# Feed-forward: the quantised product becomes bf16 integers on ScalarE ahead of its transposes, and is copied out in two pieces instead of three

## What was changed

ScalarE reads the rounded tile from `inter` (f32) in one activation of 1408 columns, takes MAGIC off and writes the integers to a new bf16 tile `q8`. TensorE transposes `q8` in place of `inter`, so the transposed blocks are bf16 in PSUM, eight to a bank; ScalarE copies them out in pieces of 8 and 3 blocks where there were 4, 4 and 3. `inter` is free for the tile after next once `q8` is written. On ScalarE's stream the new activation stands between the first and the second `gate` of a step.

```diff
+    q8 = arena.tensor("q8", [P, 2, IPAD], BF16)
...
-    T8 = [(0, 4), (4, 8), (8, IT)]
+    T8 = [(0, 8), (8, IT)]
+
+    def t8_bank(t, ring, p):
+        return banks[4 + (len(T8) * ring + p) % 2][:, :].bitcast(BF16)
...
+            def integers(t, ring):
+                act.wait_ge(s_v8, t + 1)
+                wait(act, s_t8, len(T8) * (t - 1))
+                act.activation(q8[:, ring, :], inter[:, ring, :], ACT.Copy, bias=-MAGIC).then_inc(s_q8, 1)
+
             def quantised(t, ring):
                 wait(act, s_down, t - 1)
                 for p, (a, b) in enumerate(T8):
-                    act.wait_ge(s_t8, 3 * t + p + 1)
+                    act.wait_ge(s_t8, len(T8) * t + p + 1)
                     act.activation(q8_t[:, ring, a:b, :].rearrange("p i n -> p (i n)"),
-                                   banks[4 + (3 * ring + p) % 2][:, 0:(b - a) * P], ACT.Copy, bias=-MAGIC).then_inc(s_q8t, 1)
+                                   t8_bank(t, ring, p)[:, 0:(b - a) * P], ACT.Copy).then_inc(s_q8t, 1)
...
+            integers(0, 0)
             quantised(0, 0)
 
             def step(t, ring):
                 tanh(t, ring)
                 gate_scale(t + 2, ring)
                 gate(t + 2, ring, 0)
+                integers(t + 1, 1 - ring)
                 gate(t + 2, ring, 1)
                 quantised(t + 1, 1 - ring)
                 gate(t + 2, ring, 2)
 
             steps(act, step)
             tanh(TILES - 2, 0)
+            integers(TILES - 1, 1)
             quantised(TILES - 1, 1)
...
             def up_gate(t, ring, c):
                 at, n = CHUNKS[c]
                 dve.wait_ge(s_relu, NC * t + c + 1)
-                wait(dve, s_t8, len(T8) * (t - 1))
+                wait(dve, s_q8, t - 1)
...
             def transpose_8(t, ring, pieces=range(len(T8))):
-                pe.wait_ge(s_v8, t + 1)
+                pe.wait_ge(s_q8, t + 1)
                 for p in pieces:
                     a, b = T8[p]
-                    wait(pe, s_q8t, 3 * t + p - 1)
+                    wait(pe, s_q8t, len(T8) * t + p - 1)
                     for i in range(a, b):
-                        last = pe.transpose(banks[4 + (3 * ring + p) % 2][:, (i - a) * P:(i - a + 1) * P],
-                                            inter[:, ring, i * P:(i + 1) * P], ident)
+                        last = pe.transpose(t8_bank(t, ring, p)[:, (i - a) * P:(i - a + 1) * P],
+                                            q8[:, ring, i * P:(i + 1) * P], ident_bf[:, :])
                     last.then_inc(s_t8, 1)
...
             def step(t, ring):
                 gate_up(t + 2, ring, 0)
                 gate_up(t + 2, ring, 1)
-                transpose_8(t + 1, 1 - ring, (0, 1))
+                transpose_8(t + 1, 1 - ring, (0,))
                 gate_up(t + 2, ring, 2, (0,))
-                transpose_8(t + 1, 1 - ring, (2,))
+                transpose_8(t + 1, 1 - ring, (1,))
                 gate_up(t + 2, ring, 2, (1,))
```

More of the change, by code:

```diff
@@ L1129, in ffn @@
         sem(n) for n in ("s_tx", "s_xq", "s_tgate", "s_gu", "s_relu", "s_ug", "s_inter"))
-    s_v8, s_t8, s_q8t, s_down, s_chalf, s_th, s_th1, s_g, s_mul, s_res = (
-        sem(n) for n in ("s_v8", "s_t8", "s_q8t", "s_down", "s_chalf", "s_th", "s_th1", "s_g", "s_mul", "s_res"))
+    s_v8, s_q8, s_t8, s_q8t, s_down, s_chalf, s_th, s_th1, s_g, s_mul, s_res = (
+        sem(n) for n in ("s_v8", "s_q8", "s_t8", "s_q8t", "s_down", "s_chalf", "s_th", "s_th1", "s_g", "s_mul", "s_res"))
     W_TR = [(m, i) for m in range(3) for i in range(IT)]
     DOWN = 2 * IT
-    T8 = [(0, 4), (4, 8), (8, IT)]
+    T8 = [(0, 8), (8, IT)]
+    def t8_bank(t, ring, p):
+        return banks[4 + (len(T8) * ring + p) % 2][:, :].bitcast(BF16)
     def weight_bank(k):
```

## The computation

```python
def int8_quant(x):
    gamma = jnp.max(jnp.abs(x), axis=-1, keepdims=True)
    x_q = jnp.clip(jnp.round(x * 127.0 / (gamma + EPS)), -128, 127)
    return x_q * gamma / 127.0
...
xq = int4_quant(x)
gate = bitlinear(xq, w_gate, s_gate)
up = bitlinear(xq, w_up, s_up)
gate = jnp.square(jax.nn.relu(gate))
inter = int8_quant(up * gate)
return bitlinear(inter, w_down, s_down)
```

## The kernel as it stood

| what | value |
|---|---|
| time, median of 3 runs | 1620.86 us (1619.33 to 1622.2) |
| span of the profiled execution | 1620.4 us |
| busy over the span: PE, DVE, ACT, POOL | 94%, 76%, 63%, 55% |
| stretch 1480 to 1600 us (steady feed-forward): PE, DVE, ACT, POOL busy | 119.31, 100.36, 58.16, 81.44 us of 120 |
| granted TensorE clock there | 1.00 |
| one step of the loop there | about 8.6 us |

### One profiled run, no edit

One profiled execution on the slowest core, in us unless ns is written; L12 is line 12 of the kernel. 1 busy time (PEld: TensorE's weight loads), 2 busy tenths in 40 slices (PEclk: granted clock), 3 DMA queues, 4 the chain that ended last, 5 costly groups with the idle time before them and its releaser, 6 DMA issues. The chain is left out here.

```text
span 1620.4 us, 27755 instructions
## 1 busy us (share of the span) xinstructions
PE 1517.6 (94%) x7754; PEld 1208.0 (75%) x7770; DVE 1225.8 (76%) x2052; ACT 1015.2 (63%) x2590; POOL 893.4 (55%) x698
## 2 busy tenths in 40 slices
PE   5899999999999999999999999999999999869997
PEld 4778787877777778878787877777778778655553
DVE  6777777787777778777777787777778777776886
ACT  4666667666666666666666666666666666554443
POOL 4555555465555555555555465555555555244775
PEclk9999999999999999999999999999999999989998
DMA  6001010111010010102010111010010101520322
GB/s 208 20 21 49 27 49 26 36 33 41 26 49 26 24 44 19 55 19 100 26 49 26 36 34 41 26 49 26 27 41 19 55 19 36 209 95 27 108 96 95
DMA packets 82292, 81.51 MB, mean 50 GB/s; under 512 B 5008, under 2 KB 58256, under 8 KB 82128
## 3 DMA queue, kind: packets, MB, share of 16 engines
q1 hardware_dynamic: 82256, 81.09, 15.4%
HBM read 70.58 MB, written 10.49 MB: 50 GB/s over the span
## 5 line engine op out<-in xcount | busy, mean ns | idle before, releaser
L1027 POOL TENSOR_TENSOR prob<-prob,rinv 128x512 f32<-128x512 f32 x128 | 133.8, 1045 | 324.5 <-DVE rinv L792 324.5
L440 PE MATMUL bank<-xn_hi,w_hi 128*128 (+1 forms) x768 | 306.0, 398 | 3.9 <-DVE rot_a L760 2.4
L440 PE MATMUL bank<-xn_lo,w_hi 128*128 (+1 forms) x768 | 301.1, 392 | 0.0
L440 PE MATMUL bank<-xn_hi,w_lo 128*128 (+1 forms) x768 | 300.9, 392 | 0.0
L1018 POOL TENSOR_TENSOR q_lo<-rot_a,q_hi 128x512 fp32r<-128x512 f32 x128 | 173.9, 1359 | 190.8 <-ACT q_hi L589 190.8
L1005 POOL TENSOR_TENSOR rot_b<-rot_b,cos_sin 128x512 f32<-128x512 f32 x160 | 214.2, 1339 | 5.8 <-ACT rot_b L575 5.8
L542 PE MATMUL bank<-wo_hi,o_hi 128*128 128x512 f32 x512 | 211.5, 413 | 1.4 <-DVE o_lo L886 1.4
L767 DVE TENSOR_TENSOR rot_a<-rot_a,rot_b 128x512 f32<-128x512 f32 x160 | 197.7, 1236 | 17.0 <-POOL rot_b L1005 16.0
L589 ACT ACTIVATE q_hi<-rot_a 128x512 fp32r<-128x512 f32 x128 | 80.5, 629 | 206.4 <-DVE rot_a L767 206.4
L668 ACT ACTIVATE pt_hi<-pt 128x512 fp32r<-128x512 f32 x128 | 81.0, 633 | 194.3 <-DVE pt L907 190.9
L542 PE MATMUL bank<-wo_hi,o_lo 128*128 128x512 f32 x512 | 201.4, 393 | 0.0
(11 more groups left out here) (124 smaller groups left out, 3415.5 us busy)
## 6 DMA issues: line engine op xcount, KB each, us to landing
raw<-in_L_attn_wq_dram SPq DMA_DIRECT2D x64, 256.0 KB, 2.7
raw<-in_L_attn_wo_dram SPq DMA_DIRECT2D x64, 256.0 KB, 3.1
raw<-in_L_attn_wk_dram SPq DMA_DIRECT2D x16, 256.0 KB, 2.6
raw<-in_L_attn_wv_dram SPq DMA_DIRECT2D x16, 256.0 KB, 2.5
xt<-in_L_attn_x_dram SPq DMA_DIRECT2D x16, 256.0 KB, 4.1
attention_scratch<-acc SPq DMA_DIRECT2D x16, 256.0 KB, 2.9
x_in<-in_L_attn_x_dram SPq DMA_DIRECT2D x16, 256.0 KB, 2.7
att_in<-attention_scratch SPq DMA_DIRECT2D x16, 256.0 KB, 3.0
```

The costliest lines, as they stand in the source:

```text
L440: last = pe.matmul(bank[:, :], w[:, c, k, :], rhs, start=(k == 0 and i == 0), stop=(k == KT - 1 and i == 2))
L1027: pool.tensor_tensor(cur, cur, over_keys(rinv[:, j % 2, :]), ALU.mult).then_inc(s_prob, 1)
```

## A guess before measuring

A loop across the engines was to set the steady step: 1.4 + 3.05 + 5.0 us, so 9.5 against 8.6, +12.5 us over 14 steps; with about +1.5 for start and tail, 1635 us, range 1627 to 1648.

## Measured

The edit cost 0.77% of the run time.

The kernel became slower: 1634.56 us (median of four runs, 1632.62 to 1635.65) against 1621.53 us for the kernel before on the same chip. The ratio is 1.0077, 95% interval 1.0064 to 1.0089, or 13.0 us. The profiled execution of after took 1632.62 us, its span is 1630.8 us, against 1620.4 us before. The two profiled executions so differ by 10.4 us, less than the medians: the one of after was the fastest of its four runs.

The account below looks back on a forecast made before the run.

Parts of the forecast that it names:

- It loses more than TensorE's transposes save, and the step is a loop: Steady feed-forward: TensorE's work falls 0.63 us a step, the activation adds 1.4, and a loop across engines sets 9.5 us.
- the slack: Between the end of rounding on VectorE and TensorE's transposes: 0.4 us, hiding 0.4 of the activation's 1.4 us.
- The activation's length: New ScalarE activation of 1408 columns between rounding and transposes: about 1.3 us, 1.4 with its semaphore.
- the step that failed: After the activation: ScalarE's second gate 0.69, copies 1.5 and third gate set the loop; TensorE needs only 0.5 + 0.65 + 0.2 + 0.65.
- Start and tail: Outside the steady steps: an activation added each and a few transposes lost, about +1.5 us.
- the steady steps: Steady feed-forward: 9.5 us a step against 8.6, over 14 steps +12.5 us.
- The other side: Rounding comes early enough to hide the activation; TensorE sets the step, 16 tiles save 0.63 us each, about 1611; faster 0.08.

## Review

### Why the prediction was right, and where it was not

The prediction was 1635 us, range 1627 to 1648, against 1621 before: the new activation would cost more than the shorter bf16 transposes save. Measured were 1634.56 us.

**The main cause.** The change puts an activation of 1.38 us between the rounding on VectorE and the transposes on TensorE, on a path that had 0.4 us to spare, and so turns a step that TensorE set (8.59 us) into a loop over VectorE, ScalarE, TensorE and GpSimd (9.29 us). With the activation cut to 128 columns (0.31 us) and all waits left as they are, the kernel took 1617.9 us instead of 1634.6. With it left out, and the bf16 transposes and the two copies kept, it took 1616.7. The step was 8.30 us both times, so an activation of 0.31 us costs nothing in the step, its hand-over included. The whole activation costs 17.8 us, 16.7 of them by its length beyond 128 columns, and the shorter transposes and copies return 4.7 us of it against the 1621.4 us of before.

**It loses more than TensorE's transposes save, and the step is a loop.** Forecast and borne out: the slack hides a part of the activation (the step grows by 0.99 us, from 8.30 without it to 9.29, for an activation of 1.38), and TensorE stood 1.16 us a step, released by the activation, at a granted clock that stayed 1.00 in the steady stretch.

**The activation's length.** Forecast about 1.3 us from the copies of 512 and 384 columns; it took 1.38 us. The Trainium skill, page "ScalarE: Activation LUTs", section "What ACT_TABLE_LOAD costs", gives 186 ns and 0.833 ns a column for an activation with immediate scale and bias; by it 1408 columns are an estimate of 1.36 us, and 1024 columns 1.04 us. The trace agrees, with 1.38 and 1.02 us.

**Which branch sets the loop: the step that failed.** Behind the activation the loop has two branches up to the third relu (the inner columns are worked in three chunks, and ScalarE takes relu of each): on ScalarE the second relu and the two copies, on TensorE the transposes and the third chunk's products. The prediction took ScalarE's to be the longer, about 2.2 us, and said that TensorE needs only 2.0 in the meantime. It is the other way round. With the copies cut to 128 columns the step stayed at 9.29 us and the kernel at 1632.9 us, so TensorE's branch alone holds the step. With the transposes freed from the activation the step fell to 8.81 us and the kernel to 1625.3 us; there ScalarE's branch alone takes 1.75 us, where TensorE's takes 2.25 in the kernel after. TensorE's was sized too short by a start 0.12 us behind the activation and transposes of 0.62 + 0.17 us instead of 0.5 + 0.2. ScalarE's was sized too long, because neighbouring activations overlap: the second relu begins at 1513.60 us while the activation ends at 1513.70, and the 1.75 us hold four such overlaps of about 0.1 us. A third way, from the first transposes on TensorE to the copies on ScalarE, was not in the prediction; in the trace it is as long as TensorE's branch to 0.1 us and carries the chain in 3 of 13 steps. The Trainium skill, page "ScalarE: Activation LUTs", section "What ACT_TABLE_LOAD costs", puts the overlap of activations back to back at about 93 ns. The trace agrees, with 0.10 us.

**The sizes.** The step was forecast at 9.5 us and is 9.29: the way from the end of the activation through the third relu was put at 3.05 us and is 2.83 (1513.70 to 1516.53). Start and tail were forecast at +1.5 us and are +2.7, of which 0.9 is the last down product, at a granted clock of 0.50 instead of 0.62 on average. The errors have opposite signs: the steady steps, forecast at +12.5 us over 14, are +9.1 over 13 in the traces, and start and tail make up 1.2 of the 3.4 us between them. The traces so place 11.9 us where 14 was forecast, and the medians lie 13.0 us apart. That 1635 us came within half a microsecond of 1634.56 is partly luck, then; the runs of after alone spread from 1632.6 to 1635.7. That the time is higher, and by this order, follows from the mechanism.

**The other side.** The time if the activation had been hidden was put at 1611 us, with 0.63 us saved in each tile by the bf16 transposes. Even with no activation at all the kernel took 1616.7 us and the step was 8.30 us, 0.29 less than before. By the trace of that run the transposes do save 0.62 us, but TensorE then waits 0.1 to 0.2 us for VectorE, whose multiplication of the first chunk (`up_gate`) has to free the banks, and the first products behind that wait take 0.81 us instead of 0.65. This takes back about 0.3 us. The wait and its cause were read from the trace and not tested.

### What to carry to other kernels

An operation moved to an engine with idle time (ScalarE was busy for less than half of the steady stretch) can still cost its length, less the slack, where it stands between two engines that take turns on the same tile (here 0.99 us a step of 1.38); read the slack of that hand-over in the timeline (here 0.4 us) and compare it with the operation's length, not with the engine's busy share. When the bounding engine gets work taken away, look at once for the loop that is next: here it lay only 0.3 us a step below, half of what the transposes were expected to save. And where two branches of a loop are within a few tenths of each other, add the start-up of each hand-over and take off the overlap of neighbours before saying which one sets it.

### What the runs showed of the hardware

In the chains of waits eight bf16 transposes took 0.62 us behind a pause of TensorE, and 0.45 us in the middle of running products with the activation left out; three took 0.17 us. Eight and three f32 ones took 0.87 and 0.37 us, so bf16 took about half wherever TensorE had not stood still before. The last tile's down product of eleven matmuls ran at a granted clock of 0.50 for its whole 4.88 us, 0.44 us for each matmul, where ten of the steady stretch take 2.32 us in the timeline of the same kernel, 0.23 us for each.
